# DLRM tower on one core: the first group of 32 rows computed in units of 8, 8 and 16 rows with shifted copies made by TensorE

## The edit

The rows of group 0 are gathered in three units of 8, 8 and 16 rows, in 3, 3 and 5 gathers, and each goes through its own bounce to x0per. For these units TensorE makes the factor and the shifted copies, by matmuls of x0 against shifted identity matrices, and VectorE multiplies them out of PSUM. Units 0 and 1 come before tile 0, and unit 2 stands between tiles 1 and 2. Groups 1 and on keep their DMA copies; the bounce buffer is laid out by (row, lane), so one DMA brings it back where there were four. The row numbers of all groups are added in one operation. Two pieces of w2 are loaded from SyncE's queue and the last from ScalarE's, with a semaphore each, and tile 0 waits for the pieces that it needs. The block diagonals of x0 for groups 1 and on are written by eight DMAs for each group, those of group 0 by VectorE. Layer 1 of group 1 moves from tiles 1 and 2 to tiles 2 and 3, that of group 2 from tiles 3 to 6 to tiles 4 to 6. Group 2 is gathered during tiles 0 and 1, and group 3 during tiles 2 and 3. The loads of w3 and of the top layers' weights are issued after the spreads of groups 2 and 3 instead of before them. The four warming matmuls of 512 columns that ran before layer 1 of group 0 become 22 of 128 columns at the start.

```diff
+UNITS = [(0, TB, 13, 3), (TB, TB, 13, 3), (2 * TB, 2 * TB, 8, 5)]
+NU = len(UNITS)
+UNIT_GATHERS = sum(gathers for *_, gathers in UNITS)
...
-LAYER1_IN = {1: (1, [0, 1]), 2: (1, [2, 3, 4, 5, 6])}
-VPAIRS_IN, PPAIRS_IN = {0: (1, VPAIRS)}, {0: (1, PPAIRS)}
-for group in range(2, NGROUPS):
...
     T0 = GT * (group - 1)
...
-        assert at not in PPAIRS_IN or at == 0
-        PPAIRS_IN[at] = PPAIRS_IN.get(at, ()) + (group, k)
+    PPAIRS_IN.update({T0 - 2: (group, [2]), T0 - 1: (group, [4]), T0: (group, [5, 6])})
 LAST_L1 = {T: group for T, (group, ks) in LAYER1_IN.items() if ks[-1] == NK - 1}
-X0P_IN = 1
...
-GATHERS_IN = {0: range(0, 2), 1: range(2, 5), 2: range(5, 7), 3: range(7, FPL)}
+X0P_IN = {2: 1}
+X0P_IN.update({GT * (group - 1) + 1: group for group in range(2, NGROUPS)})
+GATHERS_IN = {0: (2, range(0, 5)), 1: (2, range(5, FPL)), 2: (3, range(0, 5)), 3: (3, range(5, FPL))}
+for group in range(4, NGROUPS):
+    for i, ks in enumerate([range(0, 2), range(2, 5), range(5, 7), range(7, FPL)]):
+        GATHERS_IN[GT * (group - 3) + i] = (group, ks)
...
+            def spread_unit(u):
+                first, n, lanes, gathers = UNITS[u]
+                at = sum(g for *_, g in UNITS[:u])
+                sp.wait_ge(unit_rows_in[u], 16 * gathers)
+                sp.dma_start(t["unit_bounce"][u], unit_rows[0:n * lanes, at:at + gathers, :].rearrange("p f d -> p (f d)")
+                             ).then_inc(unit_bounced[u], 16)
+                sp.wait_ge(unit_bounced[u], 16)
+                sp.dma_start(x0per[0:F0, 0, first:first + n, :],
+                             t["unit_bounce"][u].rearrange("(b l) (f d) -> b (l f) d", l=lanes, d=D)[:, 0:F0, :]
+                             .rearrange("b f d -> f b d")).then_inc(unit_in[u], 16)
+            def spread(group):
+                p = group % 2
+                sp.wait_ge(rows_in[p], by_parity(group, 16 * FPL))
+                if group >= 2:
+                    sp.wait_ge(l1_full, after_group(group - 2))
+                sp.dma_start(t["bounce"][p], rows[:, p, :, :].rearrange("p f d -> p (f d)")).then_inc(bounced[p], 16)
+                sp.wait_ge(bounced[p], by_parity(group, 16))
+                sp.dma_start(x0per[0:F0, p, :, :],
+                             t["bounce"][p].rearrange("(b l) (f d) -> b (l f) d", l=LANES, d=D)[:, 0:F0, :]
+                             .rearrange("b f d -> f b d")).then_inc(x0_in[p], 16)
+                sp.wait_ge(x0_in[p], by_parity(group, 16))
                 for start in range(F0, PER, F0):
                     n = min(F0, PER - start)
...
+            def diagonal(group):
+                p = group % 2
+                sp.wait_ge(x0pos_ready, after_group(group))
+                if group == 1:
+                    sp.wait_ge(diag_zero, 1)
+                    sp.wait_ge(const_step, CONSTS)
+                else:
+                    sp.wait_ge(gram_ready, (group - 1) * GT)
+                for r in range(TB):
+                    sp.dma_start(x0diag[r * D:(r + 1) * D, p, :, r, :], x0pos[r * D:(r + 1) * D, p, :, :]
+                                 ).then_inc(diag_in[p], 16)
+            for u in range(NU):
+                spread_unit(u)
+            spread(1)
+            spread(2)
+            diagonal(1)
+            spread(3)
             sp.dma_start(w3[:], t["f2"].rearrange("(f g) m -> g f m", g=M)).then_inc(w3_in, 16)
             sp.dma_start(wt1[:], t["wt1"][0:384, :].rearrange("(k p) n -> p k n", p=128)).then_inc(top_in, 16)
...
-                    if not (last and g + 3 >= NG):
-                        if i == 0:
-                            number_rows(c, g + 3)
-                        gather(c, g + 3, GATHERS_IN[i])
-            for c in range(NCH):
-                chunk(c, c == NCH - 1)
+            nc.gpsimd.tensor_tensor(row_ids[:, 0:UNIT_GATHERS], ids[:, 0:UNIT_GATHERS], bases[:, 0:UNIT_GATHERS],
+                                    ALU.add).then_inc(ids_step, 1)
+            pool.wait_ge(ids_step, 1)
+            gather_unit(0)
+            nc.gpsimd.tensor_tensor(row_ids[:, UNIT_GATHERS:].rearrange("p (g k) -> p g k", k=FPL),
+                                    ids[:, UNIT_GATHERS:UNIT_GATHERS + NGROUPS * FPL]
+                                    .rearrange("p (g k) -> p g k", k=FPL),
+                                    bases[:, UNIT_GATHERS:].unsqueeze(1).broadcast_to([128, NGROUPS, FPL]),
+                                    ALU.add).then_inc(ids_step, 1)
+            gather_unit(1)
+            gather_unit(2)
+            pool.wait_ge(ids_step, 2)
+            gather(1, range(FPL))
+            for T in range(NCH * TPC - 1):
+                fold(T)
+                if T in PPAIRS_IN:
+                    multiply_pairs(*PPAIRS_IN[T])
+                if T in GATHERS_IN:
+                    gather(*GATHERS_IN[T])
...
+            def unit(u):
+                first, rows_n, *_ = UNITS[u]
+                n, banks = rows_n * D, unit_banks[u]
+                x0 = x0per[0:F0, 0, first:first + rows_n, :].rearrange("p b d -> p (b d)")
+                cols = slice(first * D, (first + rows_n) * D)
+                pe.wait_ge(unit_in[u], 16)
+                if u > 0:
+                    pe.wait_ge(x0pos_ready, u)
+                if gbank in banks:
+                    pe.wait_ge(gram_drained, 1)
+                x0_transposed(0, range(first // TB, (first + rows_n) // TB)).then_inc(x0p_full, 1)
+                if aux in banks:
+                    pe.wait_ge(l1_drained, u)
+                def shifted(s):
+                    bank = banks[s % len(banks)]
+                    if s - len(banks) == 0:
+                        pe.wait_ge(factor_ready, u + 1)
+                    elif s > len(banks):
+                        pe.wait_ge(vpairs_ready, u * NK + s - len(banks))
+                    if bank is gbank and s == 1:
+                        pe.wait_ge(x0pos_ready, u + 1)
+                    m = PAIR_ROWS[s - 1] if s else SPT * F0
+                    left = shift[:, s - 1:s - 1 + m] if s else shift_factor[:]
+                    nc.tensor.matmul(bank[0:m, 0:n], left, x0, start=True, stop=True).then_inc(shifted_full, 1)
+                def product(k):
+                    m = PAIR_ROWS[k]
+                    pe.wait_ge(vpairs_ready, u * NK + k + 1)
+                    if k == 0 and u == NU - 1:
+                        pe.wait_ge(l1_drained, 1)
+                    return nc.tensor.matmul(unit_l1bank[u][:, 0:n], w1[0:m, k, :], pairs[0:m, 0, k, cols],
+                                            start=(k == 0), stop=(k == NK - 1))
+                for s in range(NK + 1):
+                    shifted(s)
+                    if s >= 2:
+                        product(s - 2)
+                product(NK - 1).then_inc(l1_full, 1)
...
+                group, i = T // GT, T % GT
+                p = group % 2
+                if group == 0:
+                    pe.wait_ge(x1_ready, unit_of(T) + 1)
+                elif i == 0:
+                    pe.wait_ge(x1_ready, after_group(group))
...
+                        pe.wait_ge(w2l_ready, next(n for n in range(W2_PIECES) if feats[-1] < w2_cut[n + 1]) + 1)
                     n = len(feats) * M
...
             def keep_busy(matmuls):
...
+                    nc.tensor.matmul(gbank[:, 0:128], ident[:], ident[:], start=True, stop=True)
...
+            pe.wait_ge(shift_step, 7)
             pe.wait_ge(w1_step, 2)
-            pe.wait_ge(const_step, CONSTS)
-            x0_positions(0).then_inc(x0p_full, 1)
-            pe.wait_ge(x0pos_ready, 1)
-            keep_busy(4)
-            layer1(0, range(NK))
-            pe.wait_ge(w2h_ready, W2_PIECES)
-            pe.wait_ge(w2l_ready, W2_PIECES)
-            def chunk(c, last):
-                for tt in range(TPC):
-                    tile(c, tt, last)
+            unit(0)
+            unit(1)
...
+            for T in range(NCH * TPC):
+                if T == UNITS[NU - 1][0] // TB:
+                    unit(NU - 1)
...
+            def w2_high(n):
+                act.wait_ge(w2_in[n], 16)
+                nc.scalar.copy(w2h[:, w2_cut[n]:w2_cut[n + 1], :], w2raw[:, w2_cut[n]:w2_cut[n + 1], :]
+                               ).then_inc(w2h_ready, 1)
...
+                nc.scalar.copy(x0pos[:, 0, lo:hi, 0:F0],
+                               gbank[:, TB * FP + lo * F0:TB * FP + hi * F0].rearrange("p (t f) -> p t f", f=F0)
+                               ).then_inc(x0pos_ready, 1)
...
+            def unit(u):
+                first, n, *_ = UNITS[u]
+                cols, banks, bank = slice(first * D, (first + n) * D), unit_banks[u], unit_l1bank[u]
+                dve.wait_ge(factor_ready, u + 1)
+                for k in range(NK):
+                    m = PAIR_ROWS[k]
+                    dve.wait_ge(shifted_full, u * (NK + 1) + k + 2)
+                    nc.vector.tensor_tensor(pairs[0:m, 0, k, cols], banks[(k + 1) % len(banks)][0:m, 0:n * D],
```

(154 more changed lines are left out.)

284 lines of the change are left out of this document (137 added, 147 removed).

## What the kernel has to compute

```python
B, F0, D = 512, 39, 16
e = stack([tbl_f[ids[:, f]] for f in range(39)], axis=1)   # (512, 39, 16) gathered rows
x0 = xk = e
for W in (f0, f1, f2):                                     # (39*39, 128), (128*39, 128), (128*39, 128)
    z = einsum('bfd,bgd->bfgd', x0, xk).reshape(b, -1, d)
    xk = einsum('bpd,pm->bmd', z, W); outs.append(xk)
z = sum(concatenate(outs, axis=1), axis=-1)                # (512, 384)
h = concatenate([z, dense_ctx], axis=1)                    # (512, 400)
h = relu(h @ W_top1 + b_top1); h = relu(h @ W_top2 + b_top2)
y = h @ W_top3                                             # (512, 1)
```

## The kernel as it stood

| what | before |
|---|---|
| time, median of 3 runs | 686.21 us |
| profiled execution: its own time / its span | 687.57 us / 685.7 us |
| TensorE matmul busy, granted clock over the span | 642.7 us (94%), 0.99 |
| VectorE, ScalarE, GpSimd busy | 535.4, 490.4, 496.7 us |
| TensorE busy from 0 to 42.2 us | 14.06 us |
| TensorE busy from 72 to 82 us | 5.39 us of 10 |
| granted clock, 52.1 to 62 us / 82 to 122 us / 122 to 602 us | 0.83 / 0.92 / 1.00 |

### Profiler output for the unedited kernel

One profiled execution on the slowest core, in us unless ns is written; L12 is line 12 of the kernel. 1 busy time (PEld: TensorE's weight loads), 2 busy tenths in 40 slices (PEclk: granted clock), 3 DMA queues, 4 the chain that ended last, 5 costly groups with the idle time before them and its releaser, 6 DMA issues.

```text
span 685.7 us, 10858 instructions
## 1 busy us (share of the span) xinstructions
PE 642.7 (94%) x2866; PEld 491.2 (72%) x2866; DVE 535.4 (78%) x1309; ACT 490.4 (72%) x1674; POOL 496.7 (72%) x499
## 2 busy tenths in 40 slices
PE   0498699999999999999999999999999999999997
PEld 0156377777777777777777777778777777777877
DVE  0467498989898887879798887988799787977870
ACT  1146378888787777778787776777787777878871
POOL 6857489899999787887879887886888874552320
PEclk9999899999999999999999999999999999999999
DMA  8349312122121213030120303021130303000000
GB/s 206 87 102 268 92 35 64 56 49 71 32 88 28 91 17 101 9 106 7 39 80 16 103 13 107 3 73 46 24 96 13 106 8 108 2 2 1 0 1 1
DMA packets 52511, 40.30 MB, mean 59 GB/s; under 512 B 26664, under 2 KB 36726, under 8 KB 52449
## 3 DMA queue, kind: packets, MB, share of 16 engines
q1 hardware_dynamic: 42289, 35.76, 18.4%
q0 software_dynamic: 5120, 1.29, 1.7%
q10 hardware_dynamic: 5040, 2.56, 1.5%
HBM read 9.95 MB, written 1.31 MB: 16 GB/s over the span
## 4 chain that ended last, share of the span: by engine, by line
PE 87%; SPq 6%; DMA 4%; POOL 1%; issue 1%; ACT 0%; DVE 0%; DVEq 0%
PE ybank L428 20%; PE ybank L430 20%; PE ybank L429 20%; PE l1bank L396 12%; PE gbank L408 5%; PE aux L473 5%; DMA bounce<-rows 1%; SPq L248 1%; SPq L241 1%; POOL rows L286 1%; PE aux L500 1%; DMA x0per<-bounce 1%; DMA x0per<-x0per 1%; SPq L237 1%; PE gbank L384 1%
## 5 line engine op out<-in xcount | busy, mean ns | idle before, releaser
L594 ACT ACTIVATE prod<-ybank,x0pos 128x128 f32<-128x128 f32 x1536 | 417.1, 381 | 72.3 <-PE ybank L430 45.6
L428 PE MATMUL ybank<-w2h,x1h 128*128 128x512 f32 (+1 forms) x640 | 263.7, 412 | 10.9 <-DVE scaled L738 9.3
L738 DVE SCALAR_TENSOR_TENSOR scaled<-ybank,x0pos,scaled 128x128 f32<-128x128 f32 x704 | 198.8, 342 | 65.7 <-PE ybank L430 64.9
L430 PE MATMUL ybank<-w2h,x1l 128*128 128x512 f32 (+1 forms) x640 | 248.2, 388 | 0.0
L429 PE MATMUL ybank<-w2l,x1h 128*128 128x512 f32 (+1 forms) x640 | 247.8, 387 | 0.0
L286 POOL DMA_INDIRECT rows<-in_table,row_ids x160 | 175.9, 1099 | 42.2 <-issue 35.7
L744 DVE TENSOR_TENSOR added<-prod,added 128x512 f32<-128x512 f32 x192 | 172.3, 898 | 4.7 <-ACT prod L594 2.6
L317 POOL TENSOR_TENSOR both<-scaled,added 128x512 f32<-128x512 f32 x63 | 81.7, 1296 | 109.3 <-DVE added L744 109.1
L428 PEld LDWEIGHTS ybank<-w2h,x1h 128*128 128x128 f32 x640 | 121.2, 189 | 41.7 <-DVE scaled L738 13.6
L429 PEld LDWEIGHTS ybank<-w2l,x1h 128*128 128x128 f32 x640 | 121.2, 189 | 25.7
L430 PEld LDWEIGHTS ybank<-w2h,x1l 128*128 128x128 f32 x640 | 120.9, 189 | 23.5
(11 more groups left out here) (58 smaller groups left out, 244.4 us busy)
## 6 DMA issues: line engine op xcount, KB each, us to landing
pairs<-x0per SPq DMA_DIRECT2D x80, 234.0 KB
factor<-x0per SPq DMA_DIRECT2D x48, 78.0 KB
rows<-in_table,row_ids POOLq DMA_INDIRECT x160
gram<-in_f ACTq DMA_DIRECT2D x3, 832.0 KB, 11.2
x0per<-x0per SPq DMA_DIRECT2D x32, 78.0 KB
pairs<-x0per SPq DMA_DIRECT2D x16, 156.0 KB
bounce<-rows SPq DMA_DIRECT2D x16, 80.0 KB, 1.6
x0per<-bounce SPq DMA_DIRECT2D x48, 20.0 KB
```

The costliest lines, as they stand in the source:

```text
L428: nc.tensor.matmul(out, x1h[:, p, pos], high, start=True, stop=False)
L430: nc.tensor.matmul(out, x1l[:, p, pos], high, start=False, stop=True).then_inc(y_ready, 1)
L594: done = nc.scalar.activation(prod[:, n % PRODS, j * M:(j + 1) * M], ybank[q % RING][:, j * M:(j + 1) * M], ACT.Copy, scale=x0pos[:, p, i, ...
L738: last = nc.vector.scalar_tensor_tensor(out=scaled[:, slot, cols], in0=ybank[q % RING][:, cols], scalar=x0pos[:, p, i, f:f + 1], in1=start ...
```

## Expected

TensorE was taken to bound nearly all of the span. 11 us gained at the start, 9 us given back in unit 2 and an earlier tile 4 were summed as 686.2 - 13 = 673.5 us, range 667 to 681 us.

## Timing with the edit

Change in run time: +1.2%.

The changed kernel is slower: 695.69 us, median of 4 runs (694.54 to 696.77), against 686.64 us for the kernel before (median of 4). The ratio is 1.0123, with a 95% interval of 1.0089 to 1.0157. 673.5 us had been forecast.

The account below looks back on a forecast made before the run.

Parts of the forecast that it names:

- tile 4 at 79 us: Start of tile 4: about 79 us, with tiles 0 to 3 at 8 us and more, against about 92 us before.
- 686.2 - 13: Whole kernel: 13 us taken off 686.2 us, given as 673.5 us.
- Tile 0 at about 28 us, in effect 31 us: Start: tile 0 at 28 us on TensorE, in effect 31 us after VectorE's remaining work, 11 us gained.
- two units of 128 columns, some 4.5 us each: Before tile 0: units 0 and 1 take some 4.5 us each, after x0 of unit 0 at about 19 us.
- Unit 2 at 9 us: Between tiles: fifteen matmuls of 256 columns cost 6.5 us, 9 us with the exchange with VectorE and ScalarE.
- The late operand: Tile 3: a 6.80 us wait before; the weight load that held SyncE for 9.52 us now comes after group 3.
- Group 2 holds tile 3 for some 4 us, tiles at 8 us: Tile 3: group 2, gathered later, holds it some 4 us; tiles 0 to 3 run at VectorE's 8 us and more.
- The rest keeps its pace: Rest of the span: pace unchanged, as GpSimd's diagonals weren't on its path.
- The other side: Unit bounces behind weights to 25 us, unit 2 12 us, group 2 14 us late: end 689 us (slower: 0.07).

Follow-up runs that it names:

- filler in the units: Changed kernel with 54 warming matmuls and a 512-column matmul ahead of each shift matmul in the units: median 704.39 us, 688.49 us in the profiled execution.

## Review

### Why the prediction was wrong

The sign was wrong: -13 us had been forecast and +9 us was measured. The main cause is the price of the units. Units 0 and 1 took 19.7 us where some 9 us had been forecast, so that tile 0 began only 3.7 us earlier than before, and unit 2 then put 14.4 us between tiles 1 and 2. The second cause is the new order of the work of groups 1 and 2, by which an operand comes late in tile 2, which took 15.3 us.

What holds this up: with the units taken out and the old order put back the kernel took 681.65 us instead of 695.69 us. With the units taken out and the new order left in, it took 696.3 us, no less than with them. That doesn't clear the units. Without unit 2 between the tiles nothing hides the late operands of the new order: tiles 2 and 3 then take 36.6 us, and 27.3 us with the units. So the two costs don't add, and neither is read from one run alone. With the units in, the late pairs of group 1 multiplied a tile earlier shortened tile 2 by 4.1 us and lengthened unit 2 by 2.7 us; only 1.6 us came back between the starts of tiles 0 and 4. The units with the whole old order around them were not run.

The forecast had tile 4 at 79 us; it began at 97.7 us. Of these 18.7 us, 7.5 us stand at the start of tile 0 (38.5 us for 31 us "in effect"), 5.4 us in unit 2, and 5.8 us in tiles 0 to 3 (44.8 us for 39 us). (The forecast's last sum, 686.2 - 13, is 673.2 us and not 673.5 us.) Step by step:

- *Tile 0 at about 28 us, in effect 31 us.* Wrong, it was 38.5 us; the largest miss. The arrival of the first rows was right (19 us forecast, 18.8 us measured). The step that failed was "two units of 128 columns, some 4.5 us each": they took 10.0 and 9.7 us. I had sized their small matmuls by columns, a quarter of the 0.86 us of a product of 512 columns, or 0.22 us. One of 128 columns costs 0.40 us at full clock and up to 0.71 us at half clock (fp32, two records each), and a unit has fifteen of them. All ran at half clock, 1.2 GHz. As an estimate from these prices, thirty at full clock are 12 us, 3 us more than forecast; the other 7.7 us are the clock.
- *The clock.* Not thought of at all. The obvious reason, the 10 us of idle time before the first unit, is not the cause: with TensorE kept busy to within 1.2 us of the unit, the clock fell 2.4 us into it all the same, and the two units took 18.3 instead of 19.7 us. With a matmul of 512 columns added before every shift matmul the clock stayed at 2.4 GHz in the traced execution, and the two units took 17.4 us in spite of sixteen added matmuls.
- *Unit 2 at 9 us.* It took 14.4 us from its first transpose to the first matmul of tile 2. At full clock its matmuls of 256 columns cost 0.62 us, fifteen are 9.3 us where I had 6.5 us; the rest is some 4 us for the half clock from 60 us on (1.14 us each) and 0.9 us for the exchange at its end, for which I had 2.5 us.
- *The late operand.* The mechanism was right: with only the loads of w3 and the top weights issued later, the kernel before took 677.6 us instead of 688.0 us. What it leaves was put too low. Without the 9 us of unit 2 and the 4 us for group 2 the forecast leaves 35 us for tiles 0 to 3 (31 to 79 us); with the late loads alone they took 40.1 us. I had also misread a row: the wait that ends at 84.18 us lies inside tile 3, before its fifth feature group; tile 3 had begun at 74.47 us.
- *Group 2 holds tile 3 for some 4 us, tiles at 8 us.* Wrong in place. It was group 1 that was late, in tile 2: VectorE multiplies its pairs in the same tile in which TensorE needs them. TensorE waited 2.4 us and the two products right behind the wait took 3.53 instead of 1.88 us at half clock. Tile 2 took 15.3 us, 11.25 us with these pairs multiplied one tile earlier. That group 2 was gathered late did no harm here: tile 3 has no wait in it. Without the units the late gathers cost a wait of 6.0 us.
- *The rest keeps its pace.* Right: from the start of tile 8 to that of tile 63 it was 527.7 us after 528.0 us. GpSimd is busy 62 us less, and this is worth nothing, since TensorE has no gap there.
- *The other side,* an end at 689 us, had a unit 2 of 12 us and a late group 2 in it, but hung them on late rows, which were in time. That it came nearer is luck.

At the end the changed kernel loses 1.6 us more from tile 63 on, where the mean clock is 0.95 after 1.00. They lie in layer 3's matmuls of 128 columns, whose 78 records took 10.56 us instead of 8.97 us. The same lines of code took 8.97 us with the pairs of group 1 early and with filler in the units, and 11.61 us with the units undone in the new order. So these 1.6 us aren't tied to any part of the change; what decides was not tried.

The Trainium skill, in "TensorE: Matmul & The Clock Gate", Part 1, says that the half clock is the default and that sustained activity releases it. For dense tiles the traces agree (the clock is back at 43 us, in tile 0). For the units they don't: 19.65 us busy of 19.71 us at 0.50, and a fall from 1.00 in the middle of unit 2. By that rule unit 0 would have recovered; the measurement decides. The same page, section "LDWEIGHTS (loading the stationary operand)", gives the time of a weight load in ns as its columns over 1.2, so an estimate of 0.2 us for the two loads of one fp32 matmul. The traces have these two loads at 0.28 to 0.30 us at full clock and at 0.46 to 0.50 us at half clock, so the measured figures stand in its place. That 0.40 us at 128 columns and 0.62 us at 256 leave about 0.2 us that doesn't go with the columns agrees in size.

### What to carry to other kernels

Work moved to TensorE to start earlier must be priced by matmuls, not by columns, and at the clock that it will get: here 45 small fp32 matmuls cost 0.4 to 1.2 us each, and TensorE did nothing else meanwhile. When a static order is stretched to make room for an early start, check for every operand that its producer still stands a tile ahead of its consumer, and what the producer then holds up: one set of pairs in the same tile cost 4.1 us there, and moving it forward gave 2.7 us of that back one step earlier. Compare traces from a common event on, since rows arrived up to 1.6 us apart in kernels alike up to there. And time the parts of a large change one by one: here moving the weight loads gave 10 us alone, and the rest lost them and 9 us more.

### What the runs showed of the hardware that was not expected

- TensorE without a gap can lose its clock and not get it back. In units of small matmuls (39 x 128 and 117 x 128, fp32, new weights for every one) the granted clock was 0.50 over 19.7 us; with more warming matmuls it fell 2.4 us after the first unit began at full clock, and in unit 2 of the changed kernel at 60 us, four microseconds after its start. With a matmul of 512 columns ahead of every shift it stayed at 1.00 in the one traced execution. Which trait of the small matmuls does it, rows, columns or weight loads, was not separated. The busy share in the profile doesn't show it; the clock column does.
- VectorE's multiplication of 117 x 512 fp32 in SBUF took 0.69 us alone and 1.74 us while GpSimd multiplied tiles of the same shape; GpSimd's four took 6.27 us then, and 4.92 us in the changed kernel, where VectorE multiplied out of PSUM meanwhile.
- The load of the row numbers took 5.70 us where it had taken 2.38 us, and put the first gather at 7.12 us instead of 3.80 us. In five runs derived from the changed kernel it took 4.31 to 4.82 us. It is 96 KB instead of 85 KB, and the queue has two pieces of w2 right behind it instead of w1; which of these does it was not tried.
